# The front's reciprocal deviations: from GpSimd's power to VectorE's reciprocal, between the comparisons of a sort

### Which function is being tuned?

```python
def _ln(t, w, b, headc):
    m = jnp.mean(t, axis=-1, keepdims=True)
    d = t - m
    std = jnp.sqrt(jnp.sum(d * d, axis=-1, keepdims=True) / (headc - 1))
    return w * (d / (std + EPS)) + b
...
k = _ln(qkv, kln_weight, kln_bias, headc)
v = _ln(qkv, vln_weight, vln_bias, headc)
kv = jnp.einsum('bhnd,bhne->bhde', k, v) / N
out = jnp.einsum('bhnd,bhde->bhne', qkv, kv)
```

### What was edited?

GpSimd's power of -1 per round (with the wait for its own result) is taken out of `spread`. VectorE makes a `reciprocal` of the same 128x16 tile (128x8 in the last round) in `over_deviation(u)`, and GpSimd waits for it on a new semaphore, `over_ready`. `OVER_AFTER` holds the 25 places: entry u is the (level, bit) of the pass behind whose second half VectorE issues round u's reciprocal. VectorE waits for the round's `var_ready`, and from round 2 on for the product that last read the same buffer (`zed_ready`).

```diff
--- before.py
+++ after.py
@@ -59,6 +59,8 @@
 ROOTS_READY = 6 + 2 * (P // HEAD_DIM) + 3
 FRONT_AT = {(8, 6): (1, 3), (9, 6): (3, 5), (10, 6): (5, 7), (11, 10): (7, 8), (11, 6): (8, 10), (12, 11): (10, 11),
             (12, 6): (11, 13), (13, 12): (13, 15), (13, 6): (15, 17), (14, 13): (17, 19), (14, 6): (19, 21), (15, 14): (21, 22)}
+OVER_AFTER = ((5, 4), (8, 4), (8, 2), (9, 5), (9, 2), (10, 4), (10, 1), (11, 10), (11, 4), (11, 1), (12, 11), (12, 4), (12, 1),
+              (13, 12), (13, 9), (13, 5), (13, 3), (14, 12), (14, 9), (14, 5), (14, 2), (15, 14), (15, 11), (15, 4), (16, 15))
 FRONT_END = ((15, 14), (15, 6), (16, 15))
 GATED_AT = {(16, 6): (0, 6), (17, 16): (6, 18), (17, 6): (18, 26), (18, 17): (26, 43), (18, 6): (43, BLOCKS)}
 MIX_LAST = 10
@@ -500,7 +502,7 @@
             xs_ready xT_ps xT_ready devT_ps square_ready hid_ps hid_ready dev_ps dev_ready var_ps var_ready zed_ready
             z_summed z_copied diag_ready z_row_ps z_row_ready kv_final gate_ready y_params y_ready
             mix_ps mix_done mixed_stored mixed_loaded
-            dst_lane_ready slot_step hi_ready split_ready kept_stored below_ps
+            dst_lane_ready over_ready slot_step hi_ready split_ready kept_stored below_ps
             count_ready key_at_ready key_held window_in unkeyed_ready found_ready lanes_ready valid_ready lanes_f_ready edges_turned
             table_ready hot_ready built a_ready agg_done sums_kept total_ps flag_ready kept_loaded cut_consts
             cut_fields_ready edges_ready below_ready cut_ps counts_ready past_ready 
@@ -522,7 +524,7 @@
         tails_listed = [sem(f"tails_listed{k}") for k in range(TOP)]
 
         N_CONSTS = 25
-        SPREAD_LINKS = 1
+        SPREAD_LINKS = 0
         N_SMALL = 8
         N_PACK_LOADS = 4 * EXPERTS + 2 * HALVES
         N_MIX_LOADS = 6
@@ -781,16 +783,12 @@
 
 
             def spread(u, tiles, first):
-                links = first + SPREAD_LINKS * u
                 heads = tiles * HEADS
                 halves = HALVES * tiles
                 of, to = (v.rearrange("p k (h c) -> p k h c", c=HEAD_DIM)
                           for v in (dev[u % 2][:, 0:tiles, :].rearrange("p s (h n) -> p (s h) n", n=P), zed[u % 2][:, 0:halves, 0:P]))
                 by = over_std[u % 2][:, 0:heads].rearrange("p (k h) -> p k h", k=halves).unsqueeze(3).broadcast_to([P, halves, P // HEAD_DIM, HEAD_DIM])
-                pool.wait_ge(S["var_ready"], 2 * u + 2)
-                nc.gpsimd.tensor_tensor(over_std[u % 2][:, 0:heads], std_eps[u % 2][:, 0:heads], minus_one[:, 0:heads], ALU.pow).then_inc(S["pool_step"], 1)
-                pool.wait_ge(S["pool_step"], links + 1)
-
+                pool.wait_ge(S["over_ready"], u + 1)
                 pool.wait_ge(S["z_summed"], max(u, 1))
                 nc.gpsimd.tensor_tensor(to, of, by, ALU.mult).then_inc(S["zed_ready"], 1)
 
@@ -1673,6 +1671,14 @@
                                                ALU.mult).then_inc(S["x_norm"], 1)
 
 
+            def over_deviation(u):
+                heads = (2 if u < PAIRS else 1) * HEADS
+                dve.wait_ge(S["var_ready"], 2 * u + 2)
+                if u > 1:
+                    dve.wait_ge(S["zed_ready"], u)
+                nc.vector.reciprocal(over_std[u % 2][:, 0:heads], std_eps[u % 2][:, 0:heads]).then_inc(S["over_ready"], 1)
+
+
             def exchange(level, bit, half):
                 done = exchanges_before(level, bit)
                 held, into = keys[done % 2], keys[(done + 1) % 2]
@@ -1722,6 +1728,8 @@
                         exchange(*passes[n - LAG], 1)
                         if passes[n - LAG] in BIAS_AFTER:
                             rows_bias(BIAS_AFTER.index(passes[n - LAG]))
+                        if passes[n - LAG] in OVER_AFTER:
+                            over_deviation(OVER_AFTER.index(passes[n - LAG]))
                         if passes[n - LAG] in STATS_AFTER:
                             statistics(STATS_AFTER.index(passes[n - LAG]))
```

### What did one profiled run look like?

One profiled execution on the slowest core, in us unless ns is written; L12 is line 12 of the kernel. 1 busy time (PEld: TensorE's weight loads), 2 busy tenths in 40 slices (PEclk: granted clock), 3 DMA queues, 4 the chain that ended last, 5 costly groups with the idle time before them and its releaser, 6 DMA issues.

```text
span 1683.5 us, 39514 instructions
## 1 busy us (share of the span) xinstructions
PE 1417.3 (84%) x12059; PEld 1323.5 (79%) x12059; DVE 1349.0 (80%) x3945; ACT 797.1 (47%) x1958; POOL 616.9 (37%) x617
## 2 busy tenths in 40 slices
PE   0137898666389999999999999999999679999997
PEld 0136787556379999999999999999999669999996
DVE  8999999999968878788787887877878566676665
ACT  1113555255435555555554555555445345555553
POOL 1563767563312222222222222222222333335565
PEclk9758999667789999999999999999999889999999
DMA  7100000023351011110111101111111155444553
GB/s 184 19 0 1 1 1 1 1 87 109 113 170 39 35 47 38 43 45 34 47 38 42 45 34 47 38 38 47 38 47 38 68 186 135 139 123 78 85 95 54
DMA packets 71141, 102.26 MB, mean 61 GB/s; under 512 B 13790, under 2 KB 53579, under 8 KB 70823
## 3 DMA queue, kind: packets, MB, share of 16 engines
q1 hardware_dynamic: 50294, 56.99, 12.1%
q0 software_dynamic: 20352, 43.71, 9.4%
q10 hardware_dynamic: 432, 0.79, 0.1%
HBM read 45.34 MB, written 57.47 MB: 61 GB/s over the span
## 4 chain that ended last, share of the span: by engine, by line
PE 67%; DVE 23%; issue 4%; ACT 2%; DMA 2%; DVEq 1%; POOL 0%; SPq 0%; POOLq 0%; another core or an unknown queue 0%; ACTq 0%
PE turned L1394 18%; PE front L1394 17%; DVE sort_mem L1696 16%; PE turned L1376 10%; PE turned L1533 5%; PE front L1533 5%; PE front L1553 5%; DVE sort_mem L1704 2%; PE front L1423 1%; PE turned L1333 1%; PE turned L1526 1%; ACT a_ring L1130 1%; PE front L1416 1%; DVE acc_mem L2094 1%; DMA gath_mem<-in_dst 1%
## 5 line engine op out<-in xcount | busy, mean ns | idle before, releaser
L1793 DVE TENSOR_TENSOR sort_mem<-lane_bf,sort_mem 128x512 bf16<-128x512 bf16 x1372 | 518.9, 420 | 150.5 <-PE turned L1376 137.1
L1130 ACT ACTIVATE a_ring<-turned 128x384 fp32r<-128x384 f32 (+1 forms) x686 | 373.5, 545 | 417.7 <-PE turned L1376 409.7
L1394 PE MATMUL turned<-y_all,a_ring 128*128 128x258 f32 x2450 | 387.8, 296 | 8.8 <-ACT a_ring L1130 8.8
L1394 PE MATMUL front<-y_all,a_ring 128*128 128x258 f32 x2352 | 377.1, 297 | 8.2 <-ACT a_ring L1130 8.1
L1696 DVE TENSOR_TENSOR sort_mem<-sort_mem 128x320 f32<-128x320 f32 (+2 forms) x568 | 329.3, 642 | 3.0
L1394 PEld LDWEIGHTS turned<-y_all,a_ring 128*128 128x128 f32 x2450 | 318.6, 191 | 13.0 <-issue 11.4
L1394 PEld LDWEIGHTS front<-y_all,a_ring 128*128 128x128 f32 x2352 | 306.1, 190 | 12.5 <-ACT a_ring L1130 11.2
L1376 PE MATMUL turned<-sort_mem 128*128 128x128 bf16 (+1 forms) x2695 | 259.9, 217 | 4.4 <-DVE sort_mem L1793 2.2
L963 POOL DMA_INDIRECT out_rows<-base x108 | 144.2, 1335 | 160.5 <-DVE base L2105 92.5
L1376 PEld LDWEIGHTS turned<-sort_mem 128*128 128x128 bf16 x2695 | 139.7, 98 | 41.1 <-DVE sort_mem L1793 9.8
L1333 PE MATMUL turned<-ident,sort_mem 128*128 128x128 f32 x286 | 57.0, 360 | 112.1 <-DVE sort_mem L1696 111.3
(11 more groups left out here) (258 smaller groups left out, 1968.6 us busy)
## 6 DMA issues: line engine op xcount, KB each, us to landing
base<-token_lists SPq DMA_DIRECT2D x54, 258.0 KB
base<-token_lists SPq DMA_DIRECT2D x54, 130.0 KB
gated_rows<-tab_mem SPq DMA_DIRECT2D x49, 128.5 KB, 3.0
late_mem<-mixed_rows SPq DMA_DIRECT2D x49, 128.0 KB, 2.0
mixed_rows<-base SPq DMA_DIRECT2D x12, 512.0 KB, 3.3
feat_mem<-in_L_ffn_expert_w SPq DMA_DIRECT2D x18, 256.0 KB
base<-in_x SPq DMA_DIRECT2D x1, 3136.0 KB
base<-in_x SPq DMA_DIRECT2D x1, 2352.0 KB
```

The lines of the kernel that those rows point to most:

```text
L1130: nc.scalar.activation(a_ring[:, k % 2, :, :].rearrange("p s n -> p (s n)")[:, 0:width], ps_a[k % 2][:, 0:width], ACT.Copy).then_inc(S["a_ ...
L1394: last = nc.tensor.matmul(ps_agg[odd], a_ring[:, k % 2, n, :], y_part(t, part), start=(t == 0 and part == 0), stop=(t == BLOCKS - 1 and pa ...
L1793: nc.vector.tensor_tensor(hot[:, k % 2, 0:pairs, :, :], lane_bf[:, :, :].unsqueeze(1).broadcast_to([P, pairs, P, 2]), edges.unsqueeze(2).b ...
```

### How fast was the old version?

| | us |
|---|---|
| median of three runs | 1694.67 |
| the profiled execution | 1685.33 |
| its span | 1683.5 |
| VectorE busy in the span | 1349.0 |
| GpSimd busy in the span | 616.9 |
| GpSimd's 25 powers (L791), busy; shortest, median, longest of them | 101.4; 1.8, 3.2, 8.9 |
| GpSimd's 25 products (L795), busy | 65.3 |
| first and last start of a power | 72.2, 326.6 |

### What happened to the run time?

New time over old: 1.0080, so slower.

The changed kernel took 1705.6 us (median of 7 runs, 1702.01 to 1711.34) where the kernel before took 1691.75 us on the same occasions (7 runs, 1689.58 to 1698.68). The ratio is 1.0080, 95% interval 1.0057 to 1.0104: slower by about 13.5 us. The profiled execution of after took 1704.6 us (span 1702.8), that of before 1685.33 us, some 6 us under the median of its runs, so this pair lies further apart (19.3 us) than the medians do.

The account below looks back on a forecast made before the run. VectorE's sort was taken to bound the kernel from 66 to 345 us. Op 3 us plus stalls 4.5 us less 1 us in gaps made a 6.5 us loss: 1701 us, between 1693 and 1709.

Parts of the forecast that it names:

- The likeliest case forecast: Whole kernel: a time within 0.5% of the kernel before, given 67%; 9% faster and 24% slower by over 0.5%.
- VectorE bounds the stage: From 66 to 345 us VectorE's sort bounds the kernel; VectorE is busy 362.7 of the 374 us up to 440 us.
- The op, 0.12 us each, 3 us in all: VectorE's stream: each added reciprocal of 16 columns costs an estimated 0.12 us, 25 make 3 us.
- The stalls, five of 0.9 us, 4.5 us: VectorE waits for deviations in rounds 7, 10, 13, 21 and 24, right behind their level's first pass: 4.5 us.
- the one that the forecast called spared: Level 14 of the sort: no stall, since its reciprocal stands a pass later; no size given.
- GpSimd's work is off the path: GpSimd's 25 powers, 101.4 us busy, are not on the path: the chain of waits gives it 0%.
- The forecast's way to the other side: GpSimd's powers slow VectorE's comparisons; at 10% of 101 us, the change gains 3.5 us, 1691 us; no chance of its own.
- The row of 20 comparisons in 10.74 us: VectorE's sort: 20 comparisons took 10.74 us beside three GpSimd ops, cited against the powers slowing comparisons.
- Nothing behind the sort absorbs the loss: After the sort: nothing later absorbs the 6.5 us, since the cut and the aggregation start after it.
- 1 us of it falls into gaps: VectorE's stream: about 1 us of the loss falls into gaps where TensorE's front rounds hold the next turn.

### Why the prediction held in direction and fell short in size

Forecast were 1701 us (1693 to 1709) and 6.5 us of loss; measured were 1705.6 us and 13.5 us. Time and range held. The likeliest case forecast, within 0.5%, did not: the loss is 0.8%. The time came out nearer (4.6 us off) than the loss (7 us off) by luck, since the kernel before measured 1691.75 us over seven runs and not the 1694.67 us that the forecast was built on.

**The main cause**, as the largest of several parts, is VectorE's waiting for ScalarE. VectorE runs the sort and bounds this stage. Each reciprocal needs its round's deviations, and where these were not ready, the whole sort stood: 7.4 us of idle time in eight places, of the 19.4 us by which the sort ended later in the traces. With nine reciprocals issued a pass or two later and nothing else altered, the loss fell from 13.5 to 5.2 us in the timed runs, and the sort ended 5.2 us earlier in the trace. Putting the wait alone on reciprocals that nobody uses raised the loss from 4.4 to 10.0 us. The next part is nearly as large: the comparisons took 7.0 us longer in all, because GpSimd's products put off more of them.

**VectorE bounds the stage, and work moved to it costs time: right.** 25 reciprocals of a constant, without any wait for the front, cost 4.4 us (1.2 to 7.6).

**The op, 0.12 us each, 3 us in all: nearly right as a sum, by the wrong quantity.** A reciprocal of 16 columns lasted 0.248 us, twice the estimate. But it puts off its successor by 0.16 us only, 4.0 us for 25. I had taken the comparisons' times (1.05 ns a column over 105 ns) as halves of rows that merge two overlapping ones, which is neither a duration nor a step: one comparison of 256 columns lasted 0.415 us, and the next started 0.33 us after it. The reciprocals of 16 and 8 columns took 248 and 204 ns, 5.5 ns a column. The Trainium skill, VectorE: DVE Perf Modes, section "First, the fixed hardware budget", says that a reciprocal runs as an iterative divide with a repeat count of 8. The steeper slope agrees with that in kind.

**The stalls, five of 0.9 us, 4.5 us: mechanism right, size too small, places partly wrong.** They were rounds 7 and 10 with 0.89 us each as forecast, round 21 with 2.41, round 24 with 0.38, and round 13 with none; but rounds 14, 16, 17 and 19, which I had not counted, waited 0.58, 0.38, 1.12 and 0.73 us. Round 17's, at level 14, is the one that the forecast called spared. I had judged one level of before and taken the others to be like it. The distance of a place from its deviations changes from level to level and with every shift of the stream (with small products the waits were 3.6 us, with other places 3.1). Ahead of round 21's, TensorE's granted clock was also down to 0.88; what that adds was not measured apart.

**GpSimd's work is off the path, so its timing costs and gives nothing: wrong for the products, and a term about as large as the waits missed.** The powers indeed cost VectorE next to nothing (193 comparisons overlapped a power and no product; none of them was stretched by more than 0.03 us, and all together by 1.2 us at most), so there was nothing to gain by taking them away. The products behind them do: one of 512 columns puts off a comparison by some 0.85 us. Before, it was often the power that got no turn beside unbroken comparisons: five of the powers took 7.2 to 8.9 us, and the product behind each of them fell beside comparisons that read PSUM and cost 0.3 us or less. In all, 11 of 25 products put off a comparison by 0.7 us or more, and the products cost 10 us. After, the reciprocal ahead of each product let it in among comparisons from SBUF, 23 of 25 put one off, and they cost 18.6 us. Reciprocals of a constant alone, with the powers kept, already brought this to 17.1 us, so it is the operation in the row that does it and not the powers' removal. With the products cut to 64 columns in both kernels, the change costs 7.1 us instead of 13.5; part of that fall is that the waits for the deviations fell with it, from 7.4 to 3.6 us. The forecast's way to the other side, that without the powers the comparisons would run faster, looked at the right contention on the wrong operation and with the wrong sign. The row of 20 comparisons in 10.74 us that I held against it hides this: the product beside it waited over some ten of them and then put off one, which took 1.22 us instead of 0.48, and a mean over 20 does not show that.

**Nothing behind the sort absorbs the loss: right; 1 us of it falls into gaps: too little.** VectorE's idle time of before took in some 2.3 us. On the other hand a turn came late behind GpSimd's end of the front and cost 4.1 us in the trace, a term that the forecast did not have. One added reciprocal removed that in the trace, where the sort ended 3.7 us earlier, yet the timed runs showed no gain from it (1.0086 to the kernel before).

In the pair of traces the terms are 4.0 + 7.4 + 7.0 + 4.1 - 2.3 = 20.2 us, with 19.4 us measured and 0.8 us not assigned; the profiled execution of before was some 6 us under its median, which is about what parts them from the timed 13.5 us.

### What carries over to other kernels?

An operation moved into the stream of the bounding engine brings its wait along: compare its place with the time at which its input is ready in every iteration, not in one, and leave a margin, since a pass or two of delay was worth 5 us here by the traces and 8 us by the timed runs, and the op itself 4. Before freeing a slow helper engine, ask what its slowness was hiding. Here, while the helper's operation was held off, it cost the bounding engine nothing, and it cost some 0.8 us each time it was let in beside a comparison that reads SBUF alone. And read an operation's price in a dense stream as the step to its successor, not as its duration.

### What did the runs show of the hardware?

- While VectorE ran comparisons with both inputs in SBUF one behind another, a GpSimd operation that reads SBUF could be held off over many of them: a product took 32.75 us where it otherwise took 1.4, and a 49-column one 8.58 us where it otherwise took 0.5. A single small reciprocal in the row ended that within 0.2 us. In the 32.75 us 68 whole comparisons ran, a new one starting every 0.2 to 0.6 us, and in the 8.58 us 16, so here the turn was not given up between two of them.
- In the other direction a GpSimd product of 1.37 us held one comparison, and the pair took 2.08 us instead of 1.29. The Trainium skill, SBUF — State Buffer, section "SBUF: two separate sides", says that a VectorE instruction with two SBUF inputs contends with a GpSimd instruction that reads SBUF, and that whoever starts first keeps the shared ports for the whole instruction while the other blocks. The traces agree on who contends, and on the block of 0.8 us; being held off over 16 and 68 whole instructions is more than the one instruction of that rule, and here the measurement decides. Nor did every GpSimd operation that reads SBUF hold VectorE: beside the powers of 2 to 9 us no comparison was stretched by more than 0.03 us, unless a product ran there too.
- A similar operation was let in at once in other kernels: the 49-column one took 0.5 us in the four kernels that kept GpSimd's powers, and 8.58, 8.50 and 6.02 us in three without them (2.55 us in the one with the added reciprocal). What decides whether a GpSimd operation slips into an unbroken row of comparisons was not found.
